# A graph and attention network on one core: weight scatters moved between stages, item splits moved from GpSimd to ScalarE and VectorE, and the joining of rows moved from a DMA to VectorE

## The chip, the core and the metric

One core of a Trainium2 chip runs the whole program. The metric is the device time of one execution in microseconds. A TensorE matmul of f32r operands is issued three times per product (high by high, low by high, high by low), since every operand is kept as a rounded high half and the rest.

## The reference, cut to what matters

Two layers on 1250 nodes of 1024 features. The stages that the change touches lie in the first layer:

```python
edge_index = stack([src, dst])                 # 20000 edges, sorted by dst, both in 0..1249
xn = layernorm(x)
# sparse linear layer: the edges are the non-zeros of a 1024 x 1024 matrix
W  = zeros((1024, 1024)).at[src, dst].add(edge_weight)      # indices of 1024 and more are dropped
a  = xn @ W.T + bias
# linear attention on the same xn
q, k, v = elu(xn @ Wq) + 1, elu(xn @ Wk) + 1, xn @ Wv       # 16 heads
b  = (q @ (k^T v)) / (q @ k.sum(0) + 1e-6) @ Wo + bo
x  = x + a + b
```

After this come an int8 product, a second layer (graph convolution, feature attention) and a mixture of experts.

## The kernel before

**Layout.** Features lie on partitions, nodes along the free dimension (padded to 1254 = 3 x 418). `rh` and `rl` hold the high and low half of the activations, eight tiles of 128 features. Weights come as items of 128 x 1024 f32: SP loads an item into one of two `raw` slots, then an engine rounds it into `wh` (the high half) and another instruction subtracts it into `wl` (the low half, "the split"). TensorE waits on the semaphore `split` for the item and on `freed` for its banks.

**Stages.** Each stage is a block with one program for each engine; `end_phase` clears the semaphores and puts a barrier over all engines, so a stage begins when the slowest engine of the one before is done. In order: `prepare` (edge keys, degrees, the mean of x), `lkv` (`linear_kv`: layernorm, then 80 tiles of K and V), `lout` (`linear_out`: eight items of Wq, the attention output row by row into DRAM `att_s`), `out0` (`product` with Wo: rows come back from `att_s`, x is loaded again, the rows of xn are fetched from DRAM `xln_s`), `sparse` (`product` with the scattered matrix), `ffn8` and the rest. In this text they are stages 1 (`prepare`), 2 (`lkv`), 3 (`lout`), 4 (`out0`) and 5 (`sparse`).

**The scattered matrix.** The 20000 edges are 160 groups of 125, one edge on a partition, in order of the target node. `add_weights` (L205 to L211) sends a group by an indirect DMA of GpSimd that adds 125 f32 values into DRAM. There are three copies of the matrix (`CHAINS = 3`); group t goes to copy t % 3 and first waits until group t - 3 has landed. An edge whose source or target is 1024 or more, and one already summed into another, goes to a spare address: `w_spare` is D*D + partition, so the spare places of a group are up to 125 neighbouring f32 words of its copy. Since the edges are sorted by target node, and 1024 of 1250 nodes are inside, groups 0 to 129 hold some 23 such edges each, group 130 holds 94, and groups 131 to 159 hold nothing else. In the end two DMAs of 4 MB (`last_weights`, L2054) add copies 1 and 2 onto copy 0, one after the other, and SP loads the first items of stage 5 from copy 0 (`late`).

**Who does what before.** Stage 1: ACT issues three DMAs that fill the copies with zeros (L321), after its other work. Stage 2: GpSimd splits items 0 to 3, computes `rl` of the layernorm, then issues `W_LKV` = 14 groups for each of seven parts of the edge list, each after VectorE has placed that part (`halves_done`), then splits the two items of Wq that stage 3 starts with. ScalarE and VectorE split the other items of stage 2. SP stores `rh` to `xln_s` at the end (L611). Stage 3: SP fills the count matrix with zeros (L806, 6.3 MB) and loads Wq; GpSimd adds `rl` onto `xln_s` by one accumulating DMA of 5.0 MB (L821), then goes through Wq items with `W_LOUT` = 6 groups after each: in `stream_split` (L361 on) the split of item n and the groups of `beside(n)` alternate in one program, so an item's split stands behind the groups of the item before. Stage 4: the same with four groups after each of the first four items, 14 groups in all, and the two joins after items 4 and 6.

```python
for n in range(start * unroll, count):
    one(n, q, ...)        # wait raw, wait used, tensor_copy -> wh, tensor_tensor -> wl
    beside(n)             # the groups; the waits on w_added are in the same program
```

Of the kernel before, what the change touches and what calls it, by code (L numbers as in the profile page):

```python
# [25 lines left out]
W_LKV, W_LOUT = 14, 6  # L26
# [53 lines left out]
def gps_kernel(nc, a, out):  # L80
# [27 lines left out]
    with ctx, main:  # L108
# [111 lines left out]

        def prepare(ed):
# [9 lines left out]
            edges_in, rows_in, keyed, zeroed = sem("p_edges"), sem("p_edge_rows"), sem("p_keys"), sem("p_zeros")  # L231
# [5 lines left out]
            zero_rows = wl[:, SLOTS - 1, :].bitcast(F32)  # L237
            with nc.Block("prepare") as block:
# [13 lines left out]
                def _(dve):  # L252
                    link = Chain(dve, "p_link")
                    dve.memset(zero_rows, 0.0).then_inc(zeroed, 1)
# [54 lines left out]
                def _(act):  # L309
# [277 lines left out]
        def linear_kv(ed, *before):  # L587
# [3 lines left out]
            rows_out, pool_cast = sem(name + "_rows_stored"), sem(name + "_high_half")  # L591
# [13 lines left out]
            with nc.Block(name) as block:  # L605
                @block.sync
                def _(sp):
                    for stage in before:
                        stage.run("sync", sp)
                    stream_load(sp, a["l0_kv"], 16, ITEM, raw_in, split, 4, then)  # L610
                    sp.dma_start(xln_s.rearrange("k p f -> p k f"), rh[:, :, 0:NT].bitcast(F32)).then_inc(rows_out, 16)  # L611
                    sp.wait_ge(rows_out, 16)

                @block.gpsimd
                def _(pool):
# [8 lines left out]
                    carried["next"] = 2  # L624
                    pool.sem_inc(split, LEAD)
# [44 lines left out]
                def _(act):  # L670
# [10 lines left out]
                    def cast_item(h, at):  # L681

                        if at in (1, 4) and 1 <= h < PAIRS - 1:
# [25 lines left out]
                def _(dve):  # L709
# [36 lines left out]
                    def split_item(h, at):  # L746

                        if at in (1, 4) and 1 <= h < PAIRS - 1:
# [36 lines left out]
        def linear_out(ed):  # L785

            name = "lout"
            then = (a["l0_o"], ITEM, (9, 10))
            W_FROM = 7 * W_LKV
            zero_row = early_row(EARLY_ROWS - 1)  # L790
            zeroed, rows_joined, rows_back = sem(name + "_zeroed"), sem(name + "_rows_joined"), sem(name + "_rows_back")
# [10 lines left out]
            with nc.Block(name) as block:  # L802
                @block.sync
                def _(sp):
# [3 lines left out]
                    stream_load(sp, a["l0_q"], 8, ITEM, raw_in, split, 2, then)  # L808
# [3 lines left out]
                      .then_inc(c_zeroed, 16)  # L812
                    for k in range(EARLY_ROWS):
                        sp.wait_ge(store2[k % 2], 16 * (k // 2 + 1) + 16)
                        sp.dma_start(early_row(k), att_s[k]).then_inc(rows_back, 16)
# [50 lines left out]
                def _(act):  # L866
# [3 lines left out]
                    with act.Fori(0, 2) as i:  # L870
                        for q in range(4):
# [9 lines left out]
                            act.activation(ex, ex, ACT.Exp, scale=-1.0).then_inc(exped, 1)  # L881
                            for c in range(3):
# [13 lines left out]
                def _(dve):  # L896
# [4 lines left out]
                    with dve.Fori(0, 2) as i:  # L901
                        for q in range(4):
# [6 lines left out]
                            dve.sem_inc(freed, 1)  # L909
                            dve.wait_ge(store2[q % 2], i * 32 + (q // 2) * 16 + 16)  # L910
# [14 lines left out]
        def product(name, items, bias, k_tiles=KT, per=ITEM, parts=1, load=None, prep=None,  # L925
                    fetch=0, fetch_from=None, sums=False, following=None, late=None, store=None, beside=None):
# [8 lines left out]
            summed, rows_out = sem(name + "_summed"), sem(name + "_rows_out")  # L935
            kp, count = k_tiles // parts, KT * parts
# [3 lines left out]
            with nc.Block(name) as block:  # L940
# [5 lines left out]
                def _(pool):  # L946
                    stream_split(pool, name, count, per, raw_in, split, used, lambda i, q: i * 4 + q + 1, 4,
                                 then=then, beside=None if beside is None else lambda n: beside(pool, n))
# [48 lines left out]
                def _(dve):  # L997
# [9 lines left out]
                    with dve.Fori(0, count // 4) as i:  # L1007
                        for m in range(4 // parts):
                            n = i * (4 // parts) + m
                            xm = x_t[:, ds(n, 1), :].rearrange("p a (c t) -> p (a c) t", c=3)  # L1010
                            dve.wait_ge(used, i * 4 + (m + 1) * parts + SLOTS)
                            if bias is None:
                                ins = dve.tensor_tensor(xm, bank_sets(m), xm, ALU.add)
                            else:
                                ins = dve.scalar_tensor_tensor(xm, bank_sets(m), bcol[:, bias, ds(n, 1)], xm,
# [1162 lines left out]
```

## Time and profile before

| | us |
|---|---|
| median of 3 runs | 2852.52 (2847.81 to 2855.39) |
| the profiled execution, its own time | 2860.12 |
| its span in the trace | 2858.3 |
| busy: TensorE / weight loads / VectorE / ScalarE / GpSimd | 2219.5 / 2002.1 / 1055.6 / 521.1 / 1325.9 |
| stages 2, 3, 4, 5 begin at about | 46.7, 453.5, 688, 866 |

Times in the trace are microseconds from the start of the span; in a row of the timeline the first number is the start, the second the duration, and the brackets give the idle time of that engine before it and what ended it. "POOL" is GpSimd, "DVE" VectorE, "ACT" ScalarE, "PE" TensorE, "SPq", "ACTq" and "POOLq" are the sequencers that issue DMAs. A row of waits names the waiting instruction, what it waited for, the sum, the count and the longest.

### The profile page before, as it was taken

Reading aid. Unit: us, or ns where it says so; the run is one execution under the profiler, and the core shown is the slowest. Engines: PE = TensorE matmul, PEld = TensorE weight load, DVE = VectorE, ACT = ScalarE, POOL = GpSimd, SP = SyncE. Lnnn points to the kernel's source line nnn. Section 1 sums busy time; section 2 is a strip of 40 time slices with the busy share of each in tenths; the row PEclk is TensorE's granted clock in tenths of the full one; section 3 lists DMA queues with packets and bytes.
Section 4 is the critical chain, followed back from the end, with each engine's and each line's share of the span. In section 5 each row is a group of like instructions: output and inputs, shape, how many; then the busy total and the mean of one; then the engine's idle time right before and its main releaser. Section 6 shows DMA issues by size and latency. Waiting matters only on the chain. (4 is left out here: it accounts for less than half of the span.)

```text
span 2858.3 us, 34165 instructions
## 1 busy us (share of the span) xinstructions
PE 2219.5 (78%) x12813; PEld 2002.1 (70%) x12813; DVE 1055.6 (37%) x1403; ACT 521.1 (18%) x862; POOL 1325.9 (46%) x755
## 2 busy tenths in 40 slices
PE   4799914674497835569998888888779897499997
PEld 3699914563497834469996666666579897498897
DVE  4677511344003388541114444444440311311111
ACT  1322101122001010120003333333310103122221
POOL 1366583853326312566648888888422300021111
PEclk7799957797798956779999999999899995699999
DMA  7155626266692001123226676767361217578873
GB/s 292 50 114 118 163 11 183 45 48 133 127 138 61 15 1 37 37 102 93 56 58 220 216 222 213 225 212 223 94 235 41 98 54 267 237 225 300 302 227 53
DMA packets 255002, 396.18 MB, mean 139 GB/s; under 512 B 144935, under 2 KB 177470, under 8 KB 247874
## 3 DMA queue, kind: packets, MB, share of 16 engines
q1 hardware_dynamic: 76514, 251.84, 26.3%
q0 software_dynamic: 144016, 42.72, 12.5%
q10 hardware_dynamic: 34384, 100.45, 10.6%
q8 instruction: 55, 0.90, 0.1%
q14 instruction: 33, 0.27, 0.0%
HBM read 243.76 MB, written 158.87 MB: 141 GB/s over the span
## 5 line engine op out<-in xcount | busy, mean ns | idle before, releaser
L75 PE MATMUL ps<-rh,wh 128*128 128x418 f32 x1344 | 495.8, 369 | 252.0 <-POOLq L387 85.2
L76 PE MATMUL ps<-rl,wh 128*128 128x418 f32 x1344 | 480.8, 358 | 0.0
L77 PE MATMUL ps<-rh,wl 128*128 128x418 f32 x1344 | 479.7, 357 | 0.0
L210 POOL DMA_INDIRECT w_flat<-edge_weights x160 | 330.3, 2064 | 291.0 <-DMA w_flat<-edge_weights 215.4
L75 PEld LDWEIGHTS ps<-rh,wh 128*128 128x128 f32 x1344 | 260.1, 193 | 267.6 <-issue 109.1
L218 POOL DMA_INDIRECT cnt_flat<-edge_counts x160 | 327.2, 2045 | 242.0 <-DMA cnt_flat<-edge_counts 176.6
L75 PE MATMUL ps<-wh,rh 128*128 128x256 f32 x1280 | 365.4, 285 | 38.5 <-POOL rl L557 20.8
L76 PE MATMUL ps<-wl,rh 128*128 128x256 f32 x1280 | 363.7, 284 | 0.0
L77 PE MATMUL ps<-wh,rl 128*128 128x256 f32 x1280 | 363.6, 284 | 0.0
L75 PEld LDWEIGHTS ps<-wh,rh 128*128 128x128 f32 x1280 | 244.8, 191 | 40.2 <-issue 21.2
L76 PEld LDWEIGHTS ps<-rl,wh 128*128 128x128 f32 x1344 | 260.7, 194 | 9.0 <-issue 5.7
L77 PEld LDWEIGHTS ps<-rh,wl 128*128 128x128 f32 x1344 | 259.2, 193 | 3.0
L76 PEld LDWEIGHTS ps<-wl,rh 128*128 128x128 f32 x1280 | 244.9, 191 | 0.0
L77 PEld LDWEIGHTS ps<-wh,rl 128*128 128x128 f32 x1280 | 244.7, 191 | 0.0
L1402 POOL TENSOR_TENSOR wl<-raw,wh 128x1024 fp32r<-128x1024 f32 (+2 forms) x88 | 196.1, 2229 | 7.3
L381 POOL CAST wh<-raw 128x1024 fp32r<-128x1024 f32 (+1 forms) x62 | 89.1, 1437 | 227.8 <-PE ps L77 102.8
L1909 POOL DMA_INDIRECT slot_x<-xn_tok,route_ints x27 | 26.4, 979 | 337.6 <-PE ps L1936 165.8
L1400 POOL CAST wh<-raw 128x1024 fp32r<-128x1024 f32 (+2 forms) x88 | 156.6, 1780 | 26.1 <-DMA raw<-moe 26.1
L1503 ACT ACTIVATE fa_scratch<-ps 128x418 f32<-128x418 f32 (+2 forms) x176 | 96.6, 549 | 330.4 <-PE ps L1474 245.2
L75 PE MATMUL ps<-expert_high,slot_x_high 128*128 x432 | 142.8, 331 | 14.0 <-SPq L1902 9.8
L1452 PE MATMUL ps<-fa_scratch 128*128 128x418 f32 x192 | 106.3, 679 | 56.5 <-DVE fa_scratch L1579 56.3
L383 POOL TENSOR_TENSOR wl<-raw,wh 128x1024 fp32r<-128x1024 f32 (+1 forms) x62 | 140.9, 2272 | 5.1
(297 smaller groups left out, 3557.0 us busy)
## 6 DMA issues: line engine op xcount, KB each, us to landing
raw<-moe SPq DMA_DIRECT2D x64, 512.0 KB, 5.2
moe_hi<-wh SPq DMA_DIRECT2D x64, 512.0 KB, 2.6
moe_lo<-wl SPq DMA_DIRECT2D x64, 512.0 KB, 4.1
expert_high<-moe_hi SPq DMA_DIRECT2D x16, 1376.0 KB, 16.3
expert_low<-moe_lo SPq DMA_DIRECT2D x16, 1376.0 KB, 20.6
w_flat<-wl ACTq DMA_DIRECT2D x3, 4096.0 KB, 36.3
expert_high<-moe_hi SPq DMA_DIRECT2D x8, 1536.0 KB, 25.4
expert_low<-moe_lo SPq DMA_DIRECT2D x8, 1536.0 KB, 29.5
```

The costliest lines, as they stand in the source:

```text
L75: pe.matmul(out, lh, rh, start=first, stop=False)
L76: pe.matmul(out, lh, rl, start=False, stop=False)
L77: return pe.matmul(out, ll, rh, start=False, stop=last)
L210: pool.indirect_dma_start(out=w_flat[c][:, :], out_offset=bass.IndirectOffsetOnAxis(ap=self.w_index[:, t:t + 1], axis=0), in_=self.weight[ ...
L218: pool.indirect_dma_start(out=cnt_flat[:, :], out_offset=bass.IndirectOffsetOnAxis(ap=self.c_index[:, t:t + 1], axis=0), in_=self.count[:, ...
L381: pool.tensor_copy(wh[:, q % slots, 0:size], raw[:, q % 2, 0:size]).then_inc(halves, 1)
L383: pool.tensor_tensor(wl[:, q % slots, 0:size], raw[:, q % 2, 0:size], wh[:, q % slots, 0:size].bitcast(F32), ALU.subtract).then_inc(split, 1)
L1400: pool.tensor_copy(high, raw[:, at % 2, 0:size]).then_inc(rounded, 1)
L1402: pool.tensor_tensor(low, raw[:, at % 2, 0:size], high.bitcast(F32), ALU.subtract).then_inc(split, 1)
L1452: pe.matmul(ps[:, out_bank(c, h), 0:CH], table[:, 2 * h + mh, :], qf[:, x % 4, :], start=(mh == 0), stop=(mh == 1)).then_inc(outs, 1)
L1503: act.activation(dst, src, ACT.Relu, scale=-1.0).then_inc(relued, 1)
L1909: pool.indirect_dma_start(out=slot_x[:, t % 2, :], out_offset=None, in_=xn_tok[:, :], in_offset=bass.IndirectOffsetOnAxis(ap=to.slot_token ...
```

## The change

- `W_LKV` 14 to 10, `W_LOUT` 6 to 54: stage 2 issues 70 groups (98 before), stage 3 54 (48 before), stage 4 36 (14 before). Three copies stay.
- The zero fills of the copies move from ACT's queue in stage 1 to GpSimd's queue at the start of stage 2. GpSimd waits for them before it splits item 3, as before.
- Stage 2: the two Wq items of stage 3 are split by ScalarE and VectorE inside the last pair's tiles. The store of `rh` to `xln_s` goes away.
- Stage 3: GpSimd issues 54 groups and nothing else. The accumulating DMA goes away. Item n + 2 is rounded by ScalarE and subtracted by VectorE in the pass of item n; in the first four passes VectorE also adds `rh` and `rl` of two rows, and SP stores the two sums to `xln_s`. The loops of ScalarE and VectorE are written out.
- Stage 4: GpSimd issues 36 groups, waits for all of them, issues the two joins, and then splits the two items of stage 5. Items 2 to 7 are rounded by ScalarE and subtracted by VectorE. ScalarE's fetches of the xn rows stand behind its last rounding.

```diff
-W_LKV, W_LOUT = 14, 6
+W_LKV, W_LOUT = 10, 54
...
-                    act.wait_ge(x_tiles_in[3], 16)
-                    act.wait_ge(zeroed, 1)
-                    for w in w_flat:
-                        act.dma_start(w[0:D * D, :].rearrange("(p r f) o -> p r (f o)", p=P, f=D),
-                                      zero_rows.rearrange("p (r f) -> p r f", r=1).broadcast_to([P, KT, D])).then_inc(w_zeroed, 16)
...
                     stream_load(sp, a["l0_kv"], 16, ITEM, raw_in, split, 4, then)
-                    sp.dma_start(xln_s.rearrange("k p f -> p k f"), rh[:, :, 0:NT].bitcast(F32)).then_inc(rows_out, 16)
-                    sp.wait_ge(rows_out, 16)
...
                     carried["next"] = 2
+                    for w in w_flat:
+                        pool.dma_start(w[0:D * D, :].rearrange("(p r f) o -> p r (f o)", p=P, f=D),
+                                       zero_rows.rearrange("p (r f) -> p r f", r=1).broadcast_to([P, KT, D])).then_inc(w_zeroed, 16)
...
-                    pool.wait_ge(tiles, 90)
-                    for q in range(2):
-                        halve(16 + q, q, ITEM, SLOTS + q + 1, split)
...
-                        if at in (1, 4) and 1 <= h < PAIRS - 1:
+                        if at in (1, 4) and 1 <= h:
...
 # linear_out, SP
-                    stream_load(sp, a["l0_q"], 8, ITEM, raw_in, split, 2, then)
+                    for n in range(2, KT + 2):
+                        load(n)
+                        if n - 2 < KT // 2:
+                            for k in (2 * n - 4, 2 * n - 3):
+                                sp.wait_ge(row_made, k + 1)
+                                sp.dma_start(xln_s[k], early_row(k % 2)).then_inc(row_out[k % 2], 16)
...
 # linear_out, GpSimd
-                    pool.dma_start(xln_s.rearrange("k p f -> p k f"), rl[:, :, 0:NT].bitcast(F32), accum_op=ALU.add).then_inc(rows_joined, 16)
-                    stream_split(pool, name, 8, ITEM, raw_in, split, used, lambda i, q: i * 2 + q + 1, 2, slots=2, then=then,
-                                 beside=lambda n: ed.add_weights(pool, range(W_FROM + W_LOUT * n, W_FROM + W_LOUT * n + W_LOUT)))
-                    pool.wait_ge(rows_joined, 16)
+                    carried["next"] = 2
+                    pool.sem_inc(split, LEAD + 2)
+                    ed.add_weights(pool, range(W_FROM, W_FROM + W_LOUT))
...
 # linear_out, ScalarE, after the exp of item n
+                            act.wait_ge(raw_in[n % 2], 16 * (n // 2 + 2))
+                            act.copy(wh[:, n % 2, :], raw[:, n % 2, :]).then_inc(cast, 1)
...
 # linear_out, VectorE, after q of item n
+                            dve.wait_ge(cast, n + 1)
+                            dve.tensor_tensor(wl[:, n % 2, :], raw[:, n % 2, :], wh[:, n % 2, :].bitcast(F32), ALU.subtract)\
+                               .then_inc(split, 1)
+                            if n < KT // 2:
+                                for k in (2 * n, 2 * n + 1):
+                                    if k >= 2:
+                                        dve.wait_ge(row_out[k % 2], 16 * (k // 2))
+                                    dve.tensor_tensor(early_row(k % 2), rh[:, k, 0:NT].bitcast(F32), rl[:, k, 0:NT].bitcast(F32), ALU.add)\
+                                       .then_inc(row_made, 1)
...
 # product, with split_here=False (stage 4 alone)
+                        beside(pool)
+                        pool.wait_ge(split, count + LEAD)
+                        for q in range(2):
+                            pool.wait_ge(raw_in[q], 16 * (count // 2 + 1))
+                            pool.wait_ge(used, then[2][q])
+                            pool.tensor_copy(wh[:, q, :], raw[:, q, :]).then_inc(pool_cast, 1)
...
+                        if not split_here:
+                            for n in range(2, count):
+                                act.wait_ge(raw_in[n % 2], 16 * (n // 2 + 1))
+                                act.wait_ge(used, n + 1)
+                                act.copy(wh[:, n % SLOTS, :], raw[:, n % 2, :]).then_inc(cast, 1)
...
+                        split_item(2)
+                        split_item(3)
+                        for n in range(count):
+                            evict(n // 4, n % 4)
+                            if n + SLOTS < count:
+                                split_item(n + SLOTS)
...
+        def join_weights(pool):
+            held["edges"].add_weights(pool, range(7 * W_LKV + W_LOUT, ET))
+            for c in range(CHAINS):
+                pool.wait_ge(w_added[c], 16 * ((ET + CHAINS - 1 - c) // CHAINS))
+            joined = 0
+            for step in ([(0, 1), (2, 3)], [(0, 2)]) if CHAINS == 4 else ([(0, 1)], [(0, 2)]):
+                if joined:
+                    pool.wait_ge(w_joined, 16 * joined)
+                for to, of in step:
+                    pool.dma_start(w_rows[to], w_rows[of], accum_op=ALU.add, max_dma_last_dim=4096).then_inc(w_joined, 16)
+                    joined += 1
```

## Rows read from the trace of the kernel before

**Rows 1.** Waits of TensorE in stage 3 (450 to 690 us).

```profile
PE ps L75 <- POOLq L387: 85.2, 1, 85.2
PE ps L75 <- POOL wl L383: 53.5, 2, 39.5
```

**Rows 2.** Timeline of VectorE and GpSimd, end of stage 2 and stage 3.

```profile
371.55 0.45 DVE L779 TENSOR_SCALAR xres<-cst,ps 128x128 f32<-128x128 f32 x1
...
448.50 2.34 POOL L621 TENSOR_TENSOR wl<-raw,wh 128x1024 fp32r<-128x1024 f32 x1
453.60 1.69 POOL L821 DMA_DIRECT2D xln_s<-rl  x1 [2.76 <-POOLq L101]
...
502.62 1.98 POOL L210 DMA_INDIRECT w_flat<-edge_weights  x1 [40.35 <-DMA w_flat<-edge_weights]
```

**Rows 3.** Timeline, the passage from stage 1 to stage 2.

```profile
33.75 11.44 ACTq L321 DMA_DIRECT2D w_flat<-wl  x3
...
34.50 0.19 PEld L306 LDWEIGHTS ps<-xres,cst 128*128 128x128 f32 x1 [0.16 <-issue]
...
46.80 4.24 DVE L485 TENSOR_TENSOR tmp<-xres,ps 128x1254 f32<-128x1254 f32 x3 [13.47 <-PEq L564]
```

**Rows 4.** Waits of TensorE at the end of stage 2 (330 to 380 us).

```profile
PE ps L75 <- DVEq L773: 4.0, 1, 4.0
```

**Rows 5.** Timeline: GpSimd's groups 0 and 56, and VectorE's placing of part 6.

```profile
148.04 2.14 POOL L210 DMA_INDIRECT w_flat<-edge_weights  x1 [26.64 <-DVE edge_weights L744]
...
324.86 2.23 POOL L210 DMA_INDIRECT w_flat<-edge_weights  x1 [0.31 <-issue]
...
336.44 0.43 DVE L744 TENSOR_SCALAR edge_weights<-edges_scratch 125x20 int32<-125x20 f32 x1
```

**Rows 6.** Timeline of stage 3: q of items 0, 1 and 7, last store, stage 4.

```profile
471.75 1.47 DVE L906 SCALAR_TENSOR_TENSOR tmp<-ps,xres 128x1254 f32<-128x1254 f32 x1 [17.20 <-ACT xres L881]
...
490.15 1.46 DVE L906 SCALAR_TENSOR_TENSOR tmp<-ps,xres 128x1254 f32<-128x1254 f32 x1 [3.59 <-ACT xres L881]
...
659.94 1.46 DVE L906 SCALAR_TENSOR_TENSOR tmp<-ps,xres 128x1254 f32<-128x1254 f32 x1 [3.60 <-ACT xres L881]
...
675.44 0.34 ACTq L890 DMA_DIRECT2D att_s<-tmp  x1
688.06 2.05 ACTq L1039 DMA_DIRECT2D tmp<-att_s  x4
```

**Rows 7.** Groups of instructions: stage 2 (first two), stage 3 (last).

```profile
L687 ACT CAST wh<-raw 128x1024 fp32r<-128x1024 f32 x12 | 12.5, 1045 | 12.3 <-DVE edges_scratch L732 7.3 <-PE ps L77 3.9 <-issue 1.1
...
L751 DVE TENSOR_TENSOR wl<-raw,wh 128x1024 fp32r<-128x1024 f32 x12 | 14.7, 1223 | 2.4 <-ACT xres L705 1.2 <-DVE xres L766 0.5
...
L914 DVE RECIPROCAL xres<-xres 128x418 f32<-128x418 f32 x24 | 66.3, 2762 | 80.3 <-ACT xres L886 80.3
```

**Rows 8.** Issues of scatters from 500 to 590 and 590 to 640 us, median us to landing last.

```profile
w_flat<-edge_weights POOLq DMA_INDIRECT x33, 3.8
...
w_flat<-edge_weights POOLq DMA_INDIRECT x7, 20.6
```

**Rows 9.** Timeline: groups 131 and 146, the two joins, stage 5's first load.

```profile
585.22 1.98 POOL L210 DMA_INDIRECT w_flat<-edge_weights  x1 [0.30 <-issue]
...
688.99 2.00 POOL L210 DMA_INDIRECT w_flat<-edge_weights  x1 [3.78 <-issue]
...
809.95 1.38 POOL L2054 DMA_DIRECT2D w_flat<-w_flat  x1 [17.30 <-DMA w_flat<-edge_weights]
...
835.22 1.32 POOL L2054 DMA_DIRECT2D w_flat<-w_flat  x1 [16.98 <-DMA w_flat<-w_flat]
...
858.68 66.84 SPq L351 DMA_DIRECT2D raw<-w_flat  x8
```

**Rows 10.** Issues of scatters around 676 us, with little other traffic.

```profile
w_flat<-edge_weights POOLq DMA_INDIRECT x2, 10.4
```

**Rows 11.** Waits of TensorE in stage 4 (686 to 880 us).

```profile
PE ps L75 <- POOL wl L383: 18.8, 2, 14.3
```

More of the change, by code:

```diff
@@ L746, in split_item @@
                     def split_item(h, at):
[L748 removed]
+                        if at in (1, 4) and 1 <= h:
                             n = 2 * h + 2 + (at > 1)
@@ L812, in _ @@
                       .then_inc(c_zeroed, 16)
+                    for s in range(2):
+                        sp.wait_ge(row_out[s], 16 * (KT // 2))
                     for k in range(EARLY_ROWS):
@@ L869, in _ @@
                         act.sem_inc(store2[s], 16)
-                    with act.Fori(0, 2) as i:
+                    for i in range(2):
                         for q in range(4):
@@ L900, in _ @@
                     dve.sem_inc(freed, LEAD)
-                    with dve.Fori(0, 2) as i:
+                    for i in range(2):
                         for q in range(4):
@@ L925, in product @@
         def product(name, items, bias, k_tiles=KT, per=ITEM, parts=1, load=None, prep=None,
-                    fetch=0, fetch_from=None, sums=False, following=None, late=None, store=None, beside=None):
+                    fetch=0, fetch_from=None, sums=False, following=None, late=None, store=None, beside=None, split_here=True):
             raw_in = [sem(f"{name}_raw{s}") for s in range(2)]
@@ L946, in _ @@
                 def _(pool):
-                    stream_split(pool, name, count, per, raw_in, split, used, lambda i, q: i * 4 + q + 1, 4,
-                                 then=then, beside=None if beside is None else lambda n: beside(pool, n))
+                    if split_here:
+                        stream_split(pool, name, count, per, raw_in, split, used, lambda i, q: i * 4 + q + 1, 4,
+                                     then=then, beside=None if beside is None else lambda n: beside(pool, n))
+                    else:
+                        carried["next"] = 2
+                        pool.sem_inc(split, LEAD + 2)
+                        beside(pool)
+                        pool.wait_ge(split, count + LEAD)
+                        for q in range(2):
+                            pool.wait_ge(raw_in[q], 16 * (count // 2 + 1))
+                            pool.wait_ge(used, then[2][q])
+                            pool.tensor_copy(wh[:, q, :], raw[:, q, :]).then_inc(pool_cast, 1)
+                            pool.wait_ge(pool_cast, q + 1)
+                            pool.tensor_tensor(wl[:, q, :], raw[:, q, :], wh[:, q, :].bitcast(F32), ALU.subtract).then_inc(split, 1)
                 if prep is not None or load is not None:
@@ L1006, in _, with evict @@
                         dve.memset(sum_row, 0.0).then_inc(summed, 1)
[L1007 to L1015, printed above, removed]
[L1016 to L1021 removed]
+                    def evict(i, m):
+                        n = i * (4 // parts) + m
+                        xm = x_t[:, ds(n, 1), :].rearrange("p a (c t) -> p (a c) t", c=3)
+                        dve.wait_ge(used, i * 4 + (m + 1) * parts + SLOTS)
+                        if bias is None:
+                            ins = dve.tensor_tensor(xm, bank_sets(m), xm, ALU.add)
+                        else:
+                            ins = dve.scalar_tensor_tensor(xm, bank_sets(m), bcol[:, bias, ds(n, 1)], xm,
+                                                           ALU.add, ALU.add)
+                        ins.then_inc(freed, 1)
+                        if sums:
+                            dve.wait_ge(freed, n + 1 + LEAD)
+                            dve.wait_ge(summed, n + 1)
+                            dve.tensor_tensor(rows(sum_row), rows(sum_row), xm, ALU.add).then_inc(summed, 1)
@@ new lines, in split_item @@
+                    def split_item(n):
+                        dve.wait_ge(cast, n - 1)
+                        dve.tensor_tensor(wl[:, n % SLOTS, :], raw[:, n % 2, :], wh[:, n % SLOTS, :].bitcast(F32),
+                                          ALU.subtract).then_inc(split, 1)
+                    if split_here:
+                        with dve.Fori(0, count // 4) as i:
+                            for m in range(4 // parts):
+                                evict(i, m)
+                    else:
+                        split_item(2)
[4 more added lines that the diff above has]
+                                split_item(n + SLOTS)
```

39 lines of the change are left out of this document (14 added, 25 removed).

## The prediction, made before the changed kernel was run

> **What bounds the kernel now.** I read the waits of TensorE first. In stage 3 it stands 85.2 us for GpSimd at the start and 53.5 us for GpSimd's splits [rows 1]. The timeline says why: VectorE's last work of stage 2 ends at 372.0, TensorE's a little earlier, and GpSimd goes on with scatters and two splits until 450.8; stage 3 starts at 453.6, and the fourth scatter there waits 40.35 us behind the accumulating DMA of 5 MB, with the split of item 2 behind that [rows 2]. So the ends of stages 2 and 3 are set by GpSimd's program.
>
> Then I read the landing of the scatters, and this decides my forecast. Up to about 590 us a scatter lands in 3.8 us, and from there in 20.6 [rows 8]. Nothing new is transferred at that moment. But group 131 is issued at 585.2 [rows 9], and 131 is the first group whose 125 edges all go to the neighbouring spare words. I take the target addresses as the cause. The last of these 29 groups lands just before 809.95, where the first join starts [rows 9].
>
> That makes a second chain, scatters then joins then stage 5, which ends at 858.68 with stage 5's first load [rows 9]. Stages 2 and 3 shorten by their own waits, but stage 5 can't start before this chain is done.
>
> **Stages 1 and 2.** ACT issues the zero fills from 33.75 to 45.19, while TensorE's last weight load of stage 1 starts at 34.50 and the matmuls end about 0.9 us later; VectorE's stage 2 starts at 46.80 [rows 3]. Without the fills stage 2 begins 1.5 us after about 35.4, at 36.9: 9.9 us gained. GpSimd now issues the fills; the trace has no such issue of three, only one DMA of 5 MB at 1.69 us [rows 2] and ACT's 11.44 for the three [rows 3]. I take 5 us, hidden: GpSimd's first item is not due before TensorE's first tile. If its queue takes a fill only as the one before drains, it may hold GpSimd, and so the layernorm's low halves, up to 20 us; that is the upper bound, and zero the lower.
>
> The two splits of Wq items cost ScalarE 2 x 1.05 and VectorE 2 x 1.22 us [rows 7], in a stretch where both wait for tiles; with that cover gone they would cost 4.5 us. The store of `rh` crowded the loads of edge sets; TensorE stood 4.0 us for that [rows 4], which goes. VectorE's end then is 372.0 - 9.9 - 4.0 = 358.1.
>
> GpSimd: 57 scatters took from 148.04 to 324.86 plus 2.2, 3.1 us each [rows 5]. Ten per part take 31 us, about what VectorE takes to place a part, so no backlog builds. Part 6 is placed at 336.9 [rows 5], now 327.0, and ten scatters end at 358. Both end together, and stage 3 starts 2.8 us later [rows 2], at 361 (before 453.6).
>
> **Stage 3.** With items split in time, TensorE and the attention chain set the pace: q of item 0 comes 18.2 us after the start, q of item 1 another 18.4 later [rows 6]. So q of item 7 comes at 18.2 + 7 x 18.4 = 147, the last store 15.5 us after (675.44 - 659.94 [rows 6]), then about 4 us to land, as a scatter does in that stretch [rows 8], and 2.8 for the barrier: 169. The new work per item is one rounding on ScalarE (1.05) and on VectorE a split (1.22) and, in four items, two additions of whole rows (about 1.47 each, as L906 [rows 6], also over 1254 columns). VectorE's sum per item is q 1.5, split 1.2, additions 2.9, three reciprocals of 2.8 [rows 7] and three products over 418 columns, a third of 1.47 each: 15.5 of 18.4 us: it fits, and it comes after q, which TensorE waits for. The load of item 2 stands behind the 6.3 MB of zeros on SP's queue; SP also issues item n + 1 only after the rows of item n - 1 are made, which leaves about 5 us of slack. For this I add 3 us: 172 (before 234.5). Bounds: 166 if even the small stalls between items go, 185 if each item pays 2 us.
>
> GpSimd's 54 scatters need 54 x 2.3 = 124 us plus some 15 in which the zeros crowd them, so 140 of 172: off the path. Stage 4 begins at 361 + 172 = 533 (before 688.1). That is 155 us earlier.
>
> **Stage 4.** Here most of it is given back. 36 groups are left, 29 of them to the spare words alone. The other seven take 16 us. The pace of the 29 has these rows: 15 in 103.8 us in stage 3, 6.9 each; 14 in 121 us in stage 4, where x, the attention rows and the xn rows also move, 8.6 each [rows 9]; and two in flight that land in 10.4 us when little else moves, 5.2 each [rows 10]. I take 8.6 for the first 104 us (12 groups), while the same transfers run, and 6.1, the middle of 5.2 and 6.9, for the other 17, 104 us more. The joins keep 858.68 - 809.95 = 48.7 us [rows 9]. Sum from the start of stage 4: 1 + 16 + 104 + 104 + 48.7 = 274, so stage 5's first load comes at 807 (before 858.7). TensorE's own path is far shorter: 858.7 - 688.1 less the 18.8 us of waits for GpSimd's splits [rows 11] is 152 us, so the splits that move to ScalarE and VectorE, and the later fetch of the xn rows behind the last rounding, are hidden below the chain for more than 100 us.
>
> A rule that speaks to this: a scatter's landing is the same 3.8 us or 20.6 us by its addresses as I read [rows 8]. The Trainium skill, page DMA: Bandwidth & Descriptors, section "Anatomy of one DMA", fits a GpSimd-issued DMA as about 2.0 us plus bytes over 436 GB/s, wherever it writes. By that rule the 500 bytes of a scatter would always land in 2.0 us, and the 36 groups would go at the pace of issue. The trace comes within 2 us of it between 500 and 590 us and disagrees for the last 29 groups; the measurement decides.
>
> **Sum.** 858.7 - 807 = 52 us. Nothing later changes but its start. The profiled execution took 2860.1 us, so its like would take 2808; the median of the runs lies 7.6 us lower, at 2852.5, so I forecast 2800.
>
> **Rivals.**
> 1. The long landing comes from the other transfers and not from the addresses alone. Then 12 groups go at 8.6 us and the other 17 at the issue pace of 2.3: 1 + 16 + 104 + 39 + 4 + 48.7 = 213, stage 5 at 746, time 2740. For it: two of the 29 landed in 10.4 us in a quiet moment. Against: between 500 and 590 stores and loads run too, and scatters land in 3.8. Chance 0.15.
> 2. A scatter costs the same everywhere (the page's rule as a mechanism here). Then 36 x 2.3 + 4 + 48.7 = 136, TensorE's 152 decides, stage 5 at 685, time 2679. Against: [rows 8]. Chance 0.04.
> 3. VectorE becomes the bound of stage 3: the two row additions push the reciprocals behind the next q, and an item takes 24 us and not 18.4. Eight items make 45 us; time about 2845, no change. For: 15.5 of 18.4 is tight. Against: the additions come in four items only. Chance 0.07.
> 4. Slower: the 29 groups crowd each other more when GpSimd has nothing else to do but issue them beside the loads of x. It decides from a mean pace of (858.7 - 533 - 17 - 48.7) / 29 = 9.0 us; at 10 us the chain ends at 889 and the time is 2883. Against: the worst stretch seen is 8.6. Chance 0.06.
> 5. The fills on GpSimd's queue do hold it up to 20 us: 2820. Chance 0.08, inside the range.
>
> **How the numbers follow.** The forecast as worked out has 0.60. Its own bounds: 5.2 to 6.9 us for the pace and stage 4 at 525 give 2762; 8.6 throughout gives 2841. The range 2740 to 2838 takes in rival 1 and rival 5 and leaves out rivals 2 and 4, most of 3 and the far end of the pace. 0.3% (8.6 us) is about what a measurement of this kernel can tell from no change: faster by more 0.88, within 0.06, slower 0.06.
>
> **What would show it.** Right: stage 3 starts near 361 with no wait on GpSimd; q of the items comes every 18 to 19 us; stage 4 starts near 533; TensorE is idle in stage 4 from about 690 to over 800; the joins start near 758 after a scatter wait. Wrong: TensorE waiting for a split in stage 3 (rival 3 or SP's order), the fills still being issued after 60 us (rival 5), or the last 29 groups at 2.3 us (rivals 1 and 2) or over 9 (rival 4).

## The result and the profile after

| us | before | after |
|---|---|---|
| median of 4 runs each | 2853.95 (2847.81 to 2863.85) | 2806.88 (2806.78 to 2820.62) |
| the profiled execution, its own time / span | 2860.12 / 2858.3 | 2806.83 / 2804.8 |
| stages 3 and 4 begin | 453.6, 688.1 | 359.8, 531.5 |
| group 131, first join, stage 5's first load | 585.2, 810.0, 858.7 | 565.0, 748.2, 795.6 |

The ratio is 0.9844 with an interval of 0.9803 to 0.9885: 1.6% faster. The forecast was 2800 us.

Timeline of the changed kernel: start of stage 2, end of stage 2 and stage 3, stage 4 and its end.

```profile
35.31 2.90 POOL L620 DMA_DIRECT2D w_flat<-wl  x3 [34.85 <-POOLq L101]
...
349.34 0.28 DVE L773 TENSOR_SCALAR xres<-cst,ps 128x128 f32<-128x128 f32 x1
...
353.58 1.98 POOL L210 DMA_INDIRECT w_flat<-edge_weights  x1 [0.30 <-issue]
...
359.82 1.10 DVE L907 MEMSET xres<- 128x1254 f32 x1 [10.20 <-PEq L101]
...
379.08 1.47 DVE L916 SCALAR_TENSOR_TENSOR tmp<-ps,xres 128x1254 f32<-128x1254 f32 x1 [18.16 <-ACT xres L889]
...
383.63 1.23 DVE L921 TENSOR_TENSOR wl<-raw,wh 128x1024 fp32r<-128x1024 f32 x1 [3.08 <-ACT wh L891]
...
400.86 1.46 DVE L916 SCALAR_TENSOR_TENSOR tmp<-ps,xres 128x1254 f32<-128x1254 f32 x1 [3.34 <-ACT xres L889]
...
510.70 1.47 DVE L916 SCALAR_TENSOR_TENSOR tmp<-ps,xres 128x1254 f32<-128x1254 f32 x1 [3.30 <-ACT xres L889]
...
531.46 2.09 ACTq L1092 DMA_DIRECT2D tmp<-att_s  x4
...
532.30 1.98 POOL L210 DMA_INDIRECT w_flat<-edge_weights  x1 [29.08 <-issue]
...
565.02 1.98 POOL L210 DMA_INDIRECT w_flat<-edge_weights  x1 [0.30 <-issue]
...
645.50 1.98 POOL L210 DMA_INDIRECT w_flat<-edge_weights  x1 [8.13 <-DMA w_flat<-edge_weights]
...
748.16 1.38 POOL L2105 DMA_DIRECT2D w_flat<-w_flat  x1 [11.91 <-DMA w_flat<-edge_weights]
...
772.33 1.32 POOL L2105 DMA_DIRECT2D w_flat<-w_flat  x1 [22.79 <-DMA w_flat<-w_flat]
...
795.61 65.80 SPq L347 DMA_DIRECT2D raw<-w_flat  x8
...
810.82 0.69 PE L75 MATMUL ps<-rh,wh 128*128 128x418 f32 x1 [151.19 <-DVE rl L1117]
```

Set beside [rows 2], VectorE's end of stage 2 and stage 3's start lie 10 us apart and no longer 82; the row of 353.58 is GpSimd's last group of stage 2. Items 0, 1 and 7 of stage 3 (379.08, 400.86, 510.70) answer to [rows 6]. The three rows from 565.02 (group 131), over 645.50 (group 143) to the first join answer to [rows 9]. Before the last row TensorE stands still for 151.19 us: this is where the gain of the early stages went. The releaser named there is VectorE's `rl`, but stage 5 as a whole waits for the load of 795.61.

Waits of TensorE in the changed kernel, stage 3 (350 to 540 us), then stage 4 (530 to 820 us): name, sum, count, longest.

```profile
PE ps L75 <- DVE rl L1117: 14.5, 1, 14.5
PE ps L75 <- DVEq L910: 10.8, 1, 10.8
PE ps L844 <- DVE tmp L916: 8.5, 4, 4.4
PE ps L844 <- ACT xres L898: 2.1, 2, 1.1
...
PE ps L75 <- DVE rl L1117: 176.1, 3, 151.2
```

The 85.2 and 53.5 us for GpSimd of [rows 1] are gone. The 10.8 us are what the first of them has left: this wait ends at 359.90, with stage 3's first product. The 14.5 us belong to the start of stage 4 (they end at 536.48), so inside stage 3 only the 8.5 us for VectorE and 2.1 us for ScalarE are left. In stage 4, where the kernel before waited 18.8 us for GpSimd's splits [rows 11], 151.2 us in one piece are new: more than the 138.7 of [rows 1].

Issues of scatters in the changed kernel, median us to landing last: stage 3 (400 to 500 us), the last seven groups with real edges (530 to 563), groups 131 to 142 (565 to 645), groups 143 to 159 (645 to 736).

```profile
w_flat<-edge_weights POOLq DMA_INDIRECT x41, 4.4
...
w_flat<-edge_weights POOLq DMA_INDIRECT x7, 11.2
...
w_flat<-edge_weights POOLq DMA_INDIRECT x12, 19.0
...
w_flat<-edge_weights POOLq DMA_INDIRECT x17, 15.7
```

It is the same step as in [rows 8], at group 131. The last 17 groups land in 15.7 us although hardly anything else moves.

**A correction.** What stands ahead of the prediction on groups 130 and 131 is off by one. Counted from the edge list, group 131 is the mixed one, with 94 edges that lie outside and 31 inside, and groups 132 to 159, that is 28 groups, go to the spare words alone. It changes no reading: group 131 with its 94 already lands long, since group 134, which waits for it, goes out at 575.95, 10.9 us after it.

**After stage 5's load.** That load comes 63.1 us earlier (858.68 to 795.61), the span is only 53.5 us shorter. So 9.6 us are lost in stages that the change doesn't touch. The tile view of `bias_rows`, the feature attention of the second layer, shows most of it (least, median and longest ns of one matmul, first and last start). Before:

```profile
L1474 PE MATMUL ps<-bias_rows,tmp x320: 376/376/480, 1516.5 to 2031.0; 64*128 64x256 f32 x144, 64*98 64x256 f32 x16
```

After:

```profile
L1527 PE MATMUL ps<-bias_rows,tmp x320: 375/377/793, 1452.7 to 1974.5; 64*128 64x256 f32 x144, 64*98 64x256 f32 x16
```

The same 320 matmuls take 514.5 us from first to last before and 521.8 after, and some last 793 ns instead of 376. The windows of this place (us, busy us and count of PE, PEld, DVE, ACT, POOL, then the granted clock, DMA share, GB/s) say what is different. Before:

```profile
2005.20:2025.20 20.00, 18.94 (x116) 16.61 (x114) 4.98 (x6) 6.32 (x11) 15.93 (x11) 1.00 0.70 215
2025.20:2045.20 20.00, 18.84 (x102) 10.79 (x100) 9.95 (x18) 13.75 (x26) 10.49 (x7) 1.00 0.15 31
```

After:

```profile
1941.20:1961.20 20.00, 18.94 (x102) 16.51 (x100) 4.29 (x5) 5.91 (x10) 16.94 (x12) 0.88 0.52 141
1961.20:1981.20 20.00, 20.00 (x81) 15.64 (x82) 4.90 (x10) 6.13 (x10) 0.54 (x1) 0.50 0.02 0
```

The granted clock is 0.50 (1.2 GHz) for all of 1961 to 1981, after a stretch in which TensorE was 18.94 of 20 us busy and the mean clock 0.88; the same stretches before have 1.00 (2.4 GHz). The same program run a second time (the control, below) has 1.00 in the first of these stretches (1925.6 to 1945.6), and in no 20 us of its feature attention a mean below 0.74.

### The profile page after: what moved, and what is told of

It is laid out like the page before. It is cut to its first block and busy times, and to the rows that moved or that the text cites. A ratio compares the mean times of both kernels' runs of the same rounds, so it can differ in the third digit from the quotient of the medians.

```text
span 2804.8 us, 34025 instructions
## 1 busy us (share of the span) xinstructions
PE 2224.2 (79%) x12813; PEld 2009.6 (72%) x12813; DVE 1082.5 (39%) x1427; ACT 536.5 (19%) x878; POOL 1270.9 (45%) x725
## 5 line engine op out<-in xcount | busy, mean ns | idle before, releaser
L377 POOL CAST wh<-raw 128x1024 fp32r<-128x1024 f32 (+1 forms) x46 | 61.7, 1341 | 225.6 <-PE ps L77 103.9
L76 PE MATMUL ps<-expert_low,slot_x_high 128*128 x432 | 141.1, 327 | 0.0
```

The lines of the kernel that those rows point to most:

```text
L76: pe.matmul(out, lh, rl, start=False, stop=False)
L377: pool.tensor_copy(wh[:, q % slots, 0:size], raw[:, q % 2, 0:size]).then_inc(halves, 1)
```

## The experiments

**Where the spare places lie.** Three kernels, the change with only this edit (factor S = 16, 1024 and 4 words, that is 64 bytes, 4 KB and 16 bytes from one spare word to the next):

```diff
-        w_flat = [dram(f"w_flat{n}", [D * D + P, 1]) for n in range(CHAINS)]
+        w_flat = [dram(f"w_flat{n}", [D * D + P * S, 1]) for n in range(CHAINS)]
...
-    edge_consts[:, E_SPARE] = D * D + np.arange(EP)
+    edge_consts[:, E_SPARE] = D * D + S * np.arange(EP)
```

64 bytes, expected:

> The changed kernel with the spare words of a copy 64 bytes apart and not 4. Theory A, the long landing of groups 131 to 159 comes from 125 additions into neighbouring words: if the piece that matters is 64 bytes or less, the 29 groups land in about 4 us and go at the pace of issue, 2.3 us; stage 4 (begin 531.5) is then 33 us for the first seven groups + 67 + 4 + 47.5 for the joins = 152, stage 5's first load comes at 683 (795.6 in the changed kernel), time about 2695. If the piece is larger than 64 bytes, the pace stays above 5 us here and falls only with 4 KB. Theory B, the pace is set by other transfers or by GpSimd: nothing changes, 6.3 us a group, 2807.

4 KB, expected:

> The changed kernel with the spare words of a copy 4096 bytes apart. Theory A: about 4 us to land, 2.3 us a group, stage 5's first load at about 683, time about 2695, as with 64 bytes or better. The Trainium skill, page DMA: Bandwidth & Descriptors, section Latency and other measured facts, reports slower copies for row pitches of large powers of two; by that the landing could stay long with 4 KB and be short with 64 bytes. Theory B: 2807.

16 bytes, expected:

> The changed kernel with spare words 16 bytes apart: four of them in each 64 bytes, against sixteen in the changed kernel and one with 64 bytes. If the cost goes by how many additions meet in one 64-byte piece, the landing of the last 28 groups falls from 15 to 19 us to 4 to 8 and the pace to 2.3 to 3 us; stage 5's first load at 683 to 705, time 2695 to 2720. If any sharing costs the full price, 6 us a group stays: 2807.

| | time | ratio to before | landing, last groups | stage 5's load |
|---|---|---|---|---|
| changed, 4 bytes | 2806.88 | 0.9844 (0.9803 to 0.9885) | 19.0 and 15.7 | 795.6 |
| 16 bytes | 2695.02 | 0.9481 (0.9434 to 0.9528) | 4.4 | 688.2 |
| 64 bytes | 2700.34 | 0.9487 (0.9423 to 0.955) | 3.6 | 679.3 |
| 4 KB | 2694.70 | 0.9468 (0.9427 to 0.9509) | 3.6 | 682.5 |

Issues of scatters with 64 bytes, 556 to 632 us:

```profile
w_flat<-edge_weights POOLq DMA_INDIRECT x30, 3.6
```

And its timeline around the joins:

```profile
609.71 1.98 POOL L210 DMA_INDIRECT w_flat<-edge_weights  x1 [4.81 <-DMA w_flat<-edge_weights]
...
627.42 1.98 POOL L210 DMA_INDIRECT w_flat<-edge_weights  x1 [0.30 <-issue]
631.61 1.38 POOL L2105 DMA_DIRECT2D w_flat<-w_flat  x1 [2.21 <-DMA w_flat<-edge_weights]
655.78 1.32 POOL L2105 DMA_DIRECT2D w_flat<-w_flat  x1 [22.79 <-DMA w_flat<-w_flat]
```

Of the 29 groups from 131 on only two still wait, 4.81 us at 609.71 and 2.01 us at 613.70, while rows of xn are fetched; between the others lie 0.30 us of issue, and the last one costs the first join 2.21 us instead of 11.91. Same number of scatters and bytes, same stage, same other transfers: it is the addresses. That settles rivals 1 and 2. The landing at 4 KB is no longer than at 64 bytes, so the rival named for 4 KB alone is out too.

The step lies between 4 and 16 bytes (two executions with 16, four with each of the others): 15 to 19 us, then 4.4, then 3.6, with nothing more from 4 KB. This would fit a cost for additions that meet in one small piece of memory. The size of such a piece isn't shown: with 64 bytes, 16 additions would meet at 4 bytes, 4 at 16 and 1 at 64, but a piece of 16 bytes would give the large step as well. Nor do the runs part this from a cost for the whole stretch that the 125 words cover, 500 bytes or 2 KB.

Groups 0 to 130 hold spare edges too, some 23 each. Stage 3 began at 350.6 with 64 bytes, 354.7 with 4 KB and 358.1 with 16 bytes, against 359.8 (358.7 in the control below), so with 64 bytes 8 to 9 us were gained ahead of stage 3.

**The same edit in the kernel before** (S = 1024), expected:

> The kernel before, with the spare words 4096 bytes apart and nothing else changed. Theory A: the 14.6 us that TensorE stands in stage 3 before item 7, behind groups 134 to 139, go, and in stage 4 the joins start before TensorE is through; TensorE's path of stage 4, 151 us, decides: stage 5's first load at about 688 - 20 + 151 = 819 and not 858.7, time about 2815. Then the change is worth more on top of it (2815 to 2695) than it was alone (2854 to 2807). Theory B: 2854.

Measured 2783.38, ratio 0.9803 (0.9771 to 0.9835), 32 us under the 2815 expected. Stage 4 began at 657.7 (688.1 before), 30 us earlier where I had taken 20: stage 3 begins 6.7 us earlier, at 446.7, and the rest falls in stage 3, since an item's split stands there behind the groups of the item before (of TensorE's two waits in [rows 1] for such splits the second, 14.0 us, is gone). The 819 was meant as the end of TensorE's work in stage 4, 151 us after its start. That end came at 786.2, after 128.5 us. The load at 772.1 came before it, so here TensorE's path and not the load decides when stage 5 starts (first product at 791.72, against 874.94 in the kernel before).

One edit of the addresses is thus worth about as much to the kernel before (59 us, against the kernel before run beside it) as the whole change (47). And with spread words the change is worth more than without: 2783.38 to 2694.70, 89 us.

**Long landings slow other transfers too.** In the first 25 us of stage 4 the load of x, with the same bytes and the same issue, reads (first the kernel before, then the same with spread words):

```profile
xres<-x_t ACTq DMA_DIRECT2D x1, 5016.0 KB, 35.2
...
xres<-x_t ACTq DMA_DIRECT2D x1, 5016.0 KB, 17.3
```

The pair with the shares 14 and 48, below, shows it again: 29.6 us with neighbouring words and 17.5 with words 64 bytes apart, and TensorE's path of stage 4 takes 142.9 and 128.5 us.

**The change without the spare groups.** `add_weights` ends at group 131, so 29 groups are not added, 28 of spare edges and 31 real edges of group 131:

```diff
+                    if t >= 131:
+                        break
...
-                pool.wait_ge(w_added[c], 16 * ((ET + CHAINS - 1 - c) // CHAINS))
+                pool.wait_ge(w_added[c], 16 * ((131 + CHAINS - 1 - c) // CHAINS))
```

> The changed kernel without groups 131 to 159, that is without 29 of 160 scatters (work left out). Stage 4 has seven scatters and the joins: 33 + 4 + 47.5 = 85 us, and TensorE's path of 128 us decides. TensorE begins stage 5 at about 659.6 + 17 = 677 and not 810.8: time about 2673. If it stays above 2720, something else than the scatters holds stage 4.

Measured 2662.43, ratio 0.9359 (0.9325 to 0.9393), load at 626.0. Timeline, TensorE's start of stage 5:

```profile
668.35 0.69 PE L75 MATMUL ps<-rh,wh 128*128 128x418 f32 x1 [5.26 <-DVE rl L1119]
```

TensorE's idle of 151.2 us has shrunk to 5.3: that is the end of stage 4 when TensorE sets it. The load of 626.0 no longer decides, so the gain is read at TensorE's first product of stage 5. From stage 4's start it comes after 279.4 us in the changed kernel (810.82), after 171.2 with 64 bytes (694.49) and after 134.1 here. Of these 145.3 us, 108.2 are the neighbouring addresses and 37.1 what the 29 groups still cost when they land in 3.6 us.

**Shares of the stages.** Two kernels, the change with seven more groups in stage 3, and with the shares of the kernel before (98, 48 and 14 groups):

```diff
-W_LKV, W_LOUT = 10, 54
+W_LKV, W_LOUT = 10, 61
...
-W_LKV, W_LOUT = 10, 54
+W_LKV, W_LOUT = 14, 48
```

10 and 61, expected:

> The changed kernel with W_LOUT 61 and not 54: groups 124 to 130, which land quickly, go in stage 3, where GpSimd is done at 503 and the stage ends at 531. Theory chain (scatters, joins, stage 5): stage 3 keeps its length and the long groups start 33 us earlier in stage 4 but meet the loads of x; stage 5's first load comes 20 to 30 us earlier, at 765 to 775 (795.6), time 2777 to 2787. Rival, stage 4 is held by something else: 2807.

14 and 48, expected:

> The changed kernel with the shares of before, 98 groups in stage 2 and 48 in stage 3 (14 left for stage 4), all else as changed. Theory chain: what counts is when the 28 long groups can begin, since they run beside whatever the stages do. Stage 2 ends near 413 and stage 3 near 600 (GpSimd's 34 short and 14 long groups), so stage 4 begins 70 us later, but it has 14 groups, 94 us, and the joins, 47.5: stage 5's first load at about 747 against 795.6, time about 2759. Rival, the early stages count fully and the end of stage 4 keeps its distance: 72 us later, 2879.

The first: 2784.85, ratio 0.974 (0.9661 to 0.9819), load at 769.3, as expected. The second: 2783.09, ratio 0.9747 (0.9693 to 0.98), load at 772.4. Its stage 3 begins at 424.9 and its stage 4 at 615.1, 84 us later than the changed kernel's, and it is still not the longer one. Its longest wait of TensorE (330 to 600 us), the one that ends with stage 3's start:

```profile
PE ps L75 <- DVEq L910: 77.4, 1, 77.4
```

Its timeline, the first group of stage 4 and the joins:

```profile
615.88 1.98 POOL L210 DMA_INDIRECT w_flat<-edge_weights  x1 [9.94 <-issue]
...
716.71 1.38 POOL L2105 DMA_DIRECT2D w_flat<-w_flat  x1 [16.98 <-DMA w_flat<-edge_weights]
749.13 1.32 POOL L2105 DMA_DIRECT2D w_flat<-w_flat  x1 [31.03 <-DMA w_flat<-w_flat]
```

I missed its load by 25 us: stage 4 began 15 us later than the 600 expected, 14 groups took 100.8 us and not 94, 7.2 each beside the loads of stage 4, and the two joins 55.7 us and not 47.5; the first of them ran beside the fetch of the xn rows. But the rival, 72 us later, is out. With neighbouring words, what counts is not when stage 4 begins but when group 131 does. In this kernel it went out at 518.4, in stage 3; in the changed one at 565.0, after 29.1 us in which GpSimd had its quota of stage 3 done and waited for the barrier, and seven groups that took 32.7 us.

**The parts taken back one at a time.** The fills back on ACT's queue in stage 1:

```diff
+                    act.wait_ge(x_tiles_in[3], 16)
+                    act.wait_ge(zeroed, 1)
+                    for w in w_flat:
+                        act.dma_start(w[0:D * D, :].rearrange(...), zero_rows...).then_inc(w_zeroed, 16)
...
-                    for w in w_flat:
-                        pool.dma_start(w[0:D * D, :].rearrange(...), zero_rows...).then_inc(w_zeroed, 16)
```

> The changed kernel with the zero fills issued by ACT in stage 1, as before. By the prediction's term stage 2 begins 9.9 us later, near 46.3, stage 4 near 541, and all after it: stage 5's first load at 805, time 2817. Rival, the layernorm or the chain absorbs it: 2807.

Measured 2796.90, ratio 0.9806 (0.9756 to 0.9856). Stage 4 began at 542.3, 10.8 us later, as expected, but the load came at 792.3, 3.3 us earlier: groups 131 to 159 took 168.8 us here and 183.1 in the changed kernel.

The rows joined by a DMA, as in the kernel before:

```diff
+                    sp.dma_start(xln_s.rearrange("k p f -> p k f"), rh[:, :, 0:NT].bitcast(F32)).then_inc(rows_out, 16)
+                    sp.wait_ge(rows_out, 16)
...
+                    pool.dma_start(xln_s.rearrange("k p f -> p k f"), rl[:, :, 0:NT].bitcast(F32), accum_op=ALU.add).then_inc(rows_joined, 16)
...
-                                    dve.tensor_tensor(early_row(k % 2), rh[:, k, 0:NT].bitcast(F32), rl[:, k, 0:NT].bitcast(F32), ALU.add)\
-                                       .then_inc(row_made, 1)
```

> The changed kernel with the rows of xn joined as before: SP stores the high halves at the end of stage 2, and one accumulating DMA of 5 MB on GpSimd's queue opens stage 3; VectorE's eight additions and SP's eight stores go. Expected: TensorE stands about 4 us at the end of stage 2; the fourth scatter of stage 3 waits about 40 us, item 2 of Wq lands late and costs TensorE about 10 us; GpSimd ends at about 535 and not 503. Stage 4 begins about 15 us later, time about 2822. Rival, the additions on VectorE cost as much as they save: 2807.

Measured 2816.48, ratio 0.9883 (0.9804 to 0.9961). Stage 3 began at 369.9 and stage 4 at 558.3, 26.8 us later (I had expected 15). Its waits of TensorE, 340 to 560 us:

```profile
PE ps L841 <- ACT xres L895: 24.5, 3, 22.4
PE ps L75 <- DVEq L907: 15.0, 1, 15.0
```

The 15.0 us end with stage 3's first product. The 22.4 us come behind a load: beside the DMA of 5 MB and the zeros of the count matrix, the first loads of Wq items land 43.7 us after their issue, and ScalarE stands 26.06 us for one of them, which it rounds before it goes on with the attention output that TensorE waits for. The load was at 802.4, only 6.8 us later.

**The changed kernel once more**, with no edit, as a control:

> The changed kernel once more, unedited, to see how much of the differences between the experiments is the spread of the landing and of the later stages. The groups from 131 on took 183 us to the first join in its first trace, 169 and 163 us in two experiments that only begin stage 4 later. If this is spread, this trace lies anywhere from 160 to 190 us, with stage 4 at 531 plus or minus 2; if it belongs to the kernel, it is again 180 to 186.

Measured 2788.94 (2778.93 to 2803.37), ratio 0.9826 (0.978 to 0.9873). Its profiled execution had stage 4 at 532.7 and group 131 at 566.3, within 1.3 us of the first one, and yet its load at 780.6, 15 us earlier: groups 131 to 159 took 166.7 us and not 183.1. So 15 us between two executions with long landings say nothing of an edit. The fills on ACT and the rows by DMA, with their intervals around the changed kernel's ratio, are not shown to differ from it in time; their shifts of stage 3 and 4 are. Nor are the two kernels with other shares shown to be faster: their intervals overlap the control's, and their loads lie 8 and 11 us before its.

All executions with long landings, set beside each other (us):

| | stage 4 | group 131 | first join | load |
|---|---|---|---|---|
| before | 688.1 | 585.2 | 810.0 | 858.7 |
| changed | 531.5 | 565.0 | 748.2 | 795.6 |
| changed, control | 532.7 | 566.3 | 733.0 | 780.6 |
| 10 and 61 | 531.6 | 532.5 | 722.1 | 769.3 |
| 14 and 48 | 615.1 | 518.4 | 716.7 | 772.4 |
| fills on ACT | 542.3 | 575.8 | 744.5 | 792.3 |
| rows by DMA | 558.3 | 591.7 | 754.8 | 802.4 |

The load follows group 131 and not stage 4: the latest stage 4 of the six changed ones (615.1) has the second earliest load. With group 131 it rises by 30 us over 73 (518.4 to 591.7), give or take the 15 us by which one and the same kernel differs from itself.

**Spread words and other shares.** The spare words 64 bytes apart, with 14 and 48, and with 10 and 64:

> Spare words 64 bytes apart with the shares of before, 14 and 48. With the long landing the shares of the change cost time (2807 against 2783 with 14 and 48). Theory chain: with every group at 2.3 us it turns round, since the early stages now count: stage 3 begins 66 us later, stage 4 at about 592, its 14 groups and the joins (100 us) fit under TensorE's 128, stage 5's first load comes at 722, time about 2734, against 2695 to 2700 with 10 and 54. Rival, 14 and 48 is the better split in any case: below 2695.

> Spare words 64 bytes apart and W_LOUT 64: ten more groups use GpSimd's idle time in stage 3 (done at 497 of 527 with 54), 26 are left for stage 4. Theory chain: 33 + 19 x 2.3 + 4 + 47.5 = 128 us, as long as TensorE's own path there (128 us), so stage 5's first load comes at about 657 to 660 (682.5), and the time is about 2672, 23 us under the kernel with spread words alone. Rival, stage 3 gets longer because GpSimd is late: 2695.

With 14 and 48: 2710.35 (2694.37 to 2721.71), ratio 0.9526 (0.946 to 0.9592). I expected 2734 and missed. Stage 3 began at 403.9 and not 424.9, since the spare edges within groups 0 to 97 had cost time as well (TensorE waited 56.3 us there, against 77.4 above), and stage 4 at 575.4 and not 592. The load came at 685.5, but TensorE worked until 703.9, the 128 us that were expected:

```profile
709.20 0.69 PE L75 MATMUL ps<-rh,wh 128*128 128x418 f32 x1 [5.26 <-DVE rl L1117]
```

With 10 and 54 and the same words stage 5's first product comes at 694.49. So once the landing is short, TensorE's own path ends stage 4 with these shares, as expected, and the later start of stage 4 costs 14.7 us at that product. Against 4 KB (697.47) and 16 bytes (703.47) it is 11.7 and 5.7 us, one execution each. In time 34 to 39 us were expected and the intervals overlap, so a loss in time isn't shown.

With 10 and 64: 2661.08 (2655.22 to 2679.70), ratio 0.9374 (0.9327 to 0.9421), the shortest kernel that computes everything; the load is at 661.1 (657 to 660 expected) and TensorE's idle down to 25.5 us. Against 10 and 54 with the same words its load is 18.2 us earlier, and its first product of stage 5 17.0. The rest of the 39 us between the two medians isn't this edit's to claim: from stage 3's share on, the code is the same, and the profiled execution with 10 and 54 needed 21.4 us more from the feature attention to the end (1394.1 against 1372.7).

## Why the prediction was right, and where it was not

**Where most of the gain goes: right, and shown.** The prediction said that 155 us would be gained at stage 4's start and most given back behind group 131. It was 156.6 us, of which 63.1 were left at stage 5's load. That what is given back goes to group 131 and those after it is what the kernel without them shows (load at 626.0). That the addresses cause it is shown by the three kernels with spread words, not only argued; what about neighbouring addresses costs the time stays open. The count of 29 groups to the spare words alone was one too many.

**Stages 1 and 2: the time right, one of its two ends wrong.** Stage 2 began at 35.3 (36.9 forecast). GpSimd issued the fills in 2.9 us (5 assumed, up to 20 as a bound), so rival 5 is out. VectorE ended at 349.6 and not 358.1; the prediction had GpSimd and VectorE end together, but GpSimd, with its last group out at 355.6, set stage 3's start, at 359.8 (361 forecast).

**Stage 3: 171.7 us, forecast 172.** The terms shift within it. The 3 us allowed for the load of item 2 behind the zeros came, though TensorE never waited for that split: VectorE stood 3.08 us for ScalarE's rounding (row 383.63), which waited for the load, and q of item 1 came 21.8 us after q of item 0. The next three, with additions between them, came 18.8 to 19.0 us apart, those without 17.5 to 17.9 (18.4 for all). Rival 3 (24 us an item) didn't come. GpSimd's 54 groups were out at 503.2, 142.9 us after the start (140 forecast).

**Stage 4: three terms mis-sized.** The seven short groups took 32.7 us and not 16: they landed in 11.2 us, while the loads of x and of the attention rows ran, and I had priced them at the pace of issue, as if they landed in the 3.8 us of [rows 8]. With 64 bytes between the spare words the same seven land in 11.8 us, so this is not the addresses. Then groups 131 to 142 went at 80.5 / 12 = 6.7 us and not 8.6. I had taken 8.6 from the stage 4 of the kernel before, where GpSimd also split items between its groups and the loads ran beside them. Which of the two made it 8.6 wasn't tried; in the 14/48 kernel, which has no splits there but the loads, it was 7.2. The other 17 at (748.16 - 645.50) / 17 = 6.0 (6.1 forecast). The joins 47.5 (48.7). Together the load came at 795.6 and not 807: 11.4 us. That it is no more is partly luck, as the 16.7 us too few for the seven groups and the 23.5 us too many for the twelve have opposite signs. Rival 4 (10 us a group) is out, with a mean of 183.1 / 29 = 6.3.

**TensorE's own path was too long by 24 us.** I gave it 152 us from stage 4's start, the kernel before's stage 4 less the 18.8 us of waits for splits. But TensorE's waits of that stage (686 to 880 us) have this row as well:

```profile
PE ps L75 <- DVE rl L1064: 68.4, 4, 23.3
```

17.1 us of it belong to the start of stage 5; the other 51.3 us stood in the 152. In the changed kernel such waits of stage 4 sum to 24.9 us (176.1 less 151.2), and TensorE was done with the stage at 810.82 - 151.19 = 659.6, after 128.1 us. The kernel before with spread words needs 128.5, so most of the difference is again the long landings. It didn't matter for the forecast, only for how much is hidden below the chain.

**"Nothing later changes but its start" failed.** 9.6 us were lost there in the profiled execution. Over the 14 profiled executions the stretch from the feature attention to the end took 1372.7 to 1394.1 us with the same code. The 11.4 us above and these 9.6 have opposite signs, so that 2806.83 against the 2808 worked out for its like is closer than the steps were, by luck. The median of the runs was 6.9 us above the forecast, and the control's 11.1 us below it.

**The rule of the Trainium skill.** The trace had disagreed with the fit of the Trainium skill, page DMA: Bandwidth & Descriptors, section "Anatomy of one DMA". With spread words the runs come within 2 us of its 2.0 us (3.6). With neighbouring words they don't (15.7 and 19.0), for the same 500 bytes.

## What to carry to other kernels

Before moving work earlier, find the second chain that ends the same stage and ask what would end it then; here 156.6 us at a barrier were worth 63.1 behind it, and the distance between spare words was worth 92 to 116 more there (both executions of the changed kernel against the three kernels with spread words). Once that chain is short, ask again which path ends the stage: with 14 and 48 it was TensorE's own 128 us, and no longer the scatters. Where masked-out elements must be written somewhere, give each its own spare place with distance between them (16 bytes were enough for most of it here): a dump area of neighbouring words can be the costliest address of the kernel. And price a DMA by what runs beside it in its new place, not by its landing where it stood.

## What the runs showed of the hardware

- A scatter that adds 125 f32 values lands in 3.6 us when the targets are 64 bytes or 4 KB apart, in 4.4 at 16 bytes, and in 15.7 to 19.0 when they are neighbours. With three in flight on three copies the neighbours still cost 5.6 to 6.5 us each over groups 131 to 159 of the changed kernels (7.2 beside the loads of stage 4), against 2.3 us of pure issue.
- Beside such scatters into neighbouring words a load of 5 MB lands in 35.2 and 29.6 us, beside the same scatters into spread words in 17.3 and 17.5.
- Three DMAs of 4 MB were issued by GpSimd in 2.90 us and by ACT's queue in 11.44 [rows 3], 11.26 in the kernel with the fills taken back.
- The feature attention's 320 matmuls (the tile view above), with the same code, took 514.2 to 514.5 us from first to last in six of the 14 profiled executions, and 521.8 to 535.2 in the other eight, which are those with a longest matmul of 792 or 793 ns and not 480. The longest of all was the kernel with 64 bytes, where the median matmul took 455 ns and not 376. Both kinds come with and without spread words, and in two executions of the same kernel (changed, control). What decides it is open.
